# One graph-transformer layer: the second normalisation, its turns and its gate products moved into the steps of the gather stage

**Trace summary.** How to read it: one execution, slowest core, us unless ns; L and a number is a source line. 1 busy time by engine, 2 the same in 40 slices (tenths; PEclk the granted TensorE clock), 3 DMA queues, 4 the chain that set the end, 5 groups by cost and what they waited for, 6 DMA issues and landing times.

```text
span 910.3 us, 16107 instructions
## 1 busy us (share of the span) xinstructions
PE 755.8 (83%) x5098; PEld 690.4 (76%) x5099; DVE 550.3 (60%) x1382; ACT 225.8 (25%) x595; POOL 524.8 (58%) x590
## 2 busy tenths in 40 slices
PE   2689999889999999998999994754699999999800
PEld 2489988788989898898988893753488888888700
DVE  6746656446657466565655534469467777776545
ACT  2701111011212212112212114511233343333300
POOL 1277777777777777777777754100256665656300
PEclk9789999779999999999999898555699999999955
DMA  8574445333333333353333483400022222222176
GB/s 243 180 219 134 132 124 124 102 105 106 104 103 102 104 106 104 102 152 103 104 104 100 153 273 130 145 1 0 29 64 69 75 69 75 69 69 71 46 235 198
DMA packets 62649, 103.05 MB, mean 113 GB/s; under 512 B 14857, under 2 KB 43486, under 8 KB 62467
## 3 DMA queue, kind: packets, MB, share of 16 engines
q0 software_dynamic: 24192, 66.09, 24.4%
q1 hardware_dynamic: 34833, 32.44, 11.5%
q10 hardware_dynamic: 3570, 3.80, 1.3%
HBM read 85.21 MB, written 17.09 MB: 112 GB/s over the span
## 4 chain that ended last, share of the span: by engine, by line
POOL 31%; PE 31%; issue 14%; DVE 12%; DMA 6%; ACT 2%; DVEq 1%; ACTq 1%; SPq 0%; POOLq 0%
POOL e_w L398 31%; PE bank L1153 9%; PE bank L411 6%; PE bank L508 2%; PE bank L960 2%; PE bank L1227 2%; DMA e_w<-xn_rows,c_src 2%; PE bank L1233 2%; DVE aggT_parts L1278 1%; PE bank L954 1%; DVE aggT L1302 1%; PE bank L456 1%; DMA aggT<-expert_results 1%; PE bank L459 1%; PE bank L443 1%
## 5 line engine op out<-in xcount | busy, mean ns | idle before, releaser
L398 POOL DMA_INDIRECT e_w<-xn_rows,c_src x392 | 382.2, 975 | 152.3 <-issue 117.6
L411 PEld LDWEIGHTS bank<-spare,e_w 128*128 128x128 f32 x1568 | 193.3, 199 | 42.4 <-issue 34.7
L411 PE MATMUL bank<-spare,e_w 128*128 128x64 f32 x1568 | 196.4, 280 | 27.8 <-DMA e_w<-xn_rows,c_src 26.2
L563 DVE TENSOR_TENSOR aggT<-aggT,bank 128x128 f32 x98 | 27.9, 285 | 130.9 <-PE bank L411 83.5
L1153 PE MATMUL bank<-xT_parts,aggT_parts 128*128 x224 | 85.1, 390 | 5.4 <-DVE aggT_parts L1281 4.1
L1198 POOL DMA_INDIRECT expert_results<-aggT,to_idx x56 | 56.6, 1011 | 48.9 <-DVE aggT L1292 40.3
L1264 ACT ACTIVATE aggT<-bank,e_b 128x128 f32<-128x128 f32 x224 | 60.9, 384 | 94.4 <-PE bank L1233 94.4
L1183 POOL DMA_INDIRECT aggT<-xn_rows,from_idx x56 | 57.8, 1032 | 31.6 <-POOL from_idx L1179 22.0
L1153 PE MATMUL bank<-mix_w_parts,aggT_parts 128*128 x224 | 74.3, 342 | 0.0
L1281 DVE TENSOR_TENSOR aggT_parts<-aggT,aggT_parts 128x256 fp32r<-128x256 f32 (+1 forms) x112 | 55.2, 493 | 16.5 <-DVE aggT_parts L1278 0.3
L508 PE MATMUL bank<-xT,mix_w 128*128 128x128 f32 x400 | 63.2, 282 | 0.0
(11 more groups left out here) (234 smaller groups left out, 1419.2 us busy)
## 6 DMA issues: line engine op xcount, KB each, us to landing
e_w<-xn_rows,c_src POOLq DMA_INDIRECT x392, 2.8
aggT<-expert_results SPq DMA_DIRECT2D x12, 512.0 KB, 5.7
q_w<-in_L_ffn_W SPq DMA_DIRECT2D x4, 1024.0 KB, 12.5
e_w<-in_L_ffn_W SPq DMA_DIRECT2D x4, 1024.0 KB, 5.7
xn_rows<-e_w SPq DMA_DIRECT2D x5, 640.0 KB, 3.3
q_w<-xn_rows SPq DMA_DIRECT2D x25, 128.0 KB, 2.4
xn_rows<-aggT SPq DMA_DIRECT2D x5, 640.0 KB, 5.8
out<-aggT ACTq DMA_DIRECT2D x6, 512.0 KB, 4.0
```

The lines of the kernel that those rows point to most:

```text
L398: pool.indirect_dma_start(out=ring[c % RING], out_offset=None, in_=xn_rows[:, :], in_offset=bass.IndirectOffsetOnAxis(ap=c_src[:, c:c + 1] ...
L411: ins = pe.matmul(win(g)[:, m * WIN:(m + 1) * WIN], ring[s][:, m * P:(m + 1) * P], onehot[:, g % HOTS, j, :], start=(j == 0 and m == 0), s ...
L563: dve.tensor_tensor(v, v, win(g)[:, 0:KH * WIN].rearrange("p (h n) -> p h n", h=KH), ALU.add).then_inc(S["win_added"], 1)
```

**Starting point.**

- median of 3 runs: 906.84 us (906.51 to 907.17)
- the profiled execution: 912.07 us, span 910.3 us
- busy PE, DVE, ACT, POOL: 83%, 60%, 25%, 58% of the span
- gathers `e_w<-xn_rows` L398 on POOL: 392, 975 ns each, 382.2 us busy, 152.3 us idle before them, of that 117.6 us "issue"
- share of the chain that ended last: POOL L398 31%; PE, all lines, 31%; issue 14%; DVE 12%

**Reference program.**

```python
xn = layernorm(x)
agg = segment_sum(edge_weight[:, None] * xn[src], dst, 3125)        # gather, scale, add
gnn = relu(((1 + eps) * xn + agg) @ w1 + b1) @ w2 + b2
mix = xn + layernorm(relu(concat([xn, msg]) @ W1) @ W2) * g2 + b2    # msg: linear attention of 8 heads, @ Wm, layernorm
x = x + gnn + mix
xf = layernorm(x)                                                    # the second normalisation
logits = xf @ gate_w + gate_b                                        # 8 experts
top2_vals, top2_idx = top_k(softmax(logits), 2)
for e in range(8):
    y = gelu(xf @ W1[e] + b1[e]) @ W2[e] + b2[e]
    out += cw[:, e, None] * y
return x + out
```

**Patch.** The stage between the gather and the router is taken apart. Each tile's mean and variance are formed as soon as it is complete; in the following step ScalarE normalises it, TensorE turns it and multiplies it by the gate weights, and its logits are kept. For the last three tiles (`TAIL`, tiles 22 to 24) this follows the last step. Normalised rows are stored tile by tile. The groups are dealt anew over the steps. The halving of the expert weights is in another order: GpSimd takes two low parts in place of three, VectorE five, two of them at the start of the expert stage. The path for far edges (a branch not taken with these inputs) is adapted and left out here.

```diff
-    STEP_GROUPS = [3, 2, 2, 2] + [3 if n % 4 != 3 else 2 for n in range(NT - 4)] + [2, 2, 1, 1]
+    STEP_GROUPS = [2, 2, 2, 2] + [3 if n % 2 == 0 else 2 for n in range(NT - 5)] + [3, 3, 3, 3, 3]
...
+    def full_at(t):
+        last = t * CH + READY + 2
+        by_group = next((i for i in range(STEPS2) if last < FIRST_GROUP[i] + STEP_GROUPS[i]), STEPS2)
+        return max(t + STAGES - 1, by_group)
+
+    full = [[t for t in range(NT) if full_at(t) == i] for i in range(STEPS2 + 1)]
+    turned = [[]] + full[:STEPS2 - 1]
+    TAIL = full[STEPS2 - 1] + full[STEPS2]
+    ps_n = lambda t: (ps_m2, ps_hid, bank[0])[TAIL.index(t)] if t in TAIL else ps_m2
...
 # TensorE, pe_graph
+        def turn(t):
+            pe.wait_ge(S["n2_ready"], t + 1)
+            for h in range(KH):
+                ins = pe.transpose(ps_n(t)[:, D + h * P:D + (h + 1) * P], xn2(t)[:, h * P:(h + 1) * P], ident[:, :])
+            ins.then_inc(S["n2_T"], 1)
+
+        def score(t):
+            pe.wait_ge(S["n2T_ready"], t + 1)
+            for k in range(KH):
+                ins = pe.matmul(ps_n(t)[:, 0:NE], xn2T[t % 2][:, k * P:(k + 1) * P], gate_w[:, k, :], start=(k == 0), stop=(k == KH - 1))
+            ins.then_inc(S["logit_ready"], 1)
...
             if i >= 4:
                 pe.wait_ge(S["hT_ready"], i - 3)
                 pe.wait_ge(S["m2_free"], i - 3)
+                if turned_by(i) > 0:
+                    pe.wait_ge(S["logit_kept"], turned_by(i))
...
+            for t in turned[i]:
+                pe.wait_ge(S["m2_free"], i - 2)
+                turn(t)
             for g in here[1:2]:
                 pe_group(pe, g)
+            for t in turned[i]:
+                score(t)
...
 # VectorE, dve_graph
             if terms[t] == 2:
                 dve.wait_ge(S[done], count)
-                return dve.bn_stats(stats[:, t, :], row(t))
+                dve_link(dve, dve.bn_stats(stats[:, t, :], row(t)))
+                dve.bn_aggr(mv[:, t, :], stats[:, t, :]).then_inc(S["var_ready"], 1)
+
+        def invert(t):
+            dve.wait_ge(S["std_ready"], 2 * t + 2)
+            dve.reciprocal(inv2[:, t, :], std2[:, t, :]).then_inc(S["inv_ready"], 1)
+
+        def keep_logits(t):
+            dve.wait_ge(S["logit_ready"], t + 1)
+            dve.tensor_tensor(logits[:, t, :], ps_n(t)[:, 0:NE], gate_b[:, :], ALU.add).then_inc(S["logit_kept"], 1)
...
+            for t in turned[i]:
+                invert(t)
             add(here[0])
...
             for g in here[1:2]:
                 add(g)
+            for t in turned[i]:
+                keep_logits(t)
...
 # ScalarE, act_graph
+        def roots(t):
+            act.wait_ge(S["var_ready"], t + 1)
+            act.activation(std2[:, t, 0:1], mv[:, t, 1:2], ACT.Sqrt, bias=epsln[:, 0:1]).then_inc(S["std_ready"], 1)
+            act.wait_ge(S["std_ready"], 2 * t + 1)
+            act.activation(std2[:, t, 1:2], std2[:, t, 0:1], ACT.Copy, scale=-1.0).then_inc(S["std_ready"], 1)
+
+        def normalise(t):
+            act.wait_ge(S["inv_ready"], t + 1)
+            act.activation(shift2[:, t:t + 1], mv[:, t, 0:1], ACT.Copy, scale=inv2[:, t, 1:2]).then_inc(S["shift_ready"], 1)
+            if t >= 3:
+                act.wait_ge(S["n2_T"], t - 2)
+                act.wait_ge(n2_stored[t % 3], 16 * (t // 3))
+            act.wait_ge(S["shift_ready"], t + 1)
+            act.activation(xn2(t), xres[:, t, :], ACT.Identity, scale=inv2[:, t, 0:1], bias=shift2[:, t:t + 1]).then_inc(S["n2_ready"], 1)
+
+        def keep_turned(t):
+            act.wait_ge(S["n2_T"], t + 1)
+            act.activation(xn2T[t % 2], ps_n(t)[:, D:2 * D], ACT.Copy).then_inc(S["n2T_ready"], 1)
...
-    splits = [part_w1(*W1_PIECES[0]), part_w1(*W1_PIECES[1]), part_w1(*W1_PIECES[2]), part_w2(0), part_w1(*W1_PIECES[3]), part_w2(1), part_w2(2)]
-    POOL_LOWS = 3
+    splits = [part_w2(0), part_w1(*W1_PIECES[1]), part_w1(*W1_PIECES[0]), part_w1(*W1_PIECES[2]), part_w1(*W1_PIECES[3]), part_w2(1), part_w2(2)]
+    POOL_LOWS = 2
...
-    def dve_norm(dve): ...      # as the functions above print them: all three go
-    def pe_norm(pe): ...
-    def act_norm(act): ...
...
 # VectorE, dve_experts
-        for i in range(3):
+        take_low(dve, len(splits) - 2)
+        step(0)
+        take_low(dve, len(splits) - 1)
+        for i in range(1, 3):
             step(i)
```

More of the change, by code:

```diff
@@ L145, in graph_layer @@
     kx = eb2[:, D:3 * D]
+    xn2 = lambda t: x_t[t % 3][:, 0:D]
+    xn2T = [eb2[:, (1 + b) * D:(2 + b) * D] for b in range(2)]
     hT = spare[:, 4 * D:6 * D].rearrange("p (h n) -> p h n", n=P)
@@ L158, in g1T @@
         return halves(eb2[:, 6 * D:7 * D] if t < 5 else eb2[:, 4 * D:5 * D] if t == NT - 1 else eb2[:, 3 * D:4 * D])
+    logits = sb("logits", [P, NT, NE])
     ks = sb("ks", [P, KH]); b2sum = sb("b2sum", [P, D])
@@ L368, in graph_layer @@
     FIRST_GROUP = [NT + sum(STEP_GROUPS[:i]) for i in range(STEPS2)]
+    def full_at(t):
[5 more added lines that the diff above has]
+    TAIL = full[STEPS2 - 1] + full[STEPS2]
+    turned_by = lambda i: sum(len(v) for v in turned[:i])
+    assert all(len(v) <= 1 for v in turned) and len(TAIL) <= 3 and not any(turned[:STAGES])
+    ps_n = lambda t: (ps_m2, ps_hid, bank[0])[TAIL.index(t)] if t in TAIL else ps_m2
     def win(g):
@@ L541, in pe_graph @@
         pe_g2(pe, NT - 1)
+        pe.wait_ge(S["m2_free"], NT + 1)
+        pe.wait_ge(S["logit_kept"], TAIL[0])
+        for n, t in enumerate(TAIL):
+            if n == 1:
+                pe.wait_ge(S["hT_ready"], NT)
+            if n == 2:
+                pe.wait_ge(S["mzT_ready"], NT)
+                pe.wait_ge(S["den_ready"], NT)
+            turn(t)
+            if n > 0:
+                score(t - 1)
+        score(NT - 1)
     def dve_graph(dve):
@@ L677, in dve_graph @@
         for t in range(NT - 3, NT):
-            ins = add_g2(t)
-        dve_link(dve, ins)
+            add_g2(t)
+            if t - 1 in TAIL:
+                invert(t - 1)
+        invert(NT - 1)
+        for t in TAIL:
+            keep_logits(t)
+        dve.wait_ge(S["logit_kept"], NT)
     def act_graph(act):
@@ L703, in act_graph @@
                 act.activation(sd2[:, 1:2], mv2[:, 1, 1:2], ACT.Sqrt, bias=epsln[:, 0:1]).then_inc(S["sd2_ready"], 1)
+            for t in turned[i]:
+                normalise(t)
             relu_after(here[0])
@@ L707, in act_graph @@
                 act.activation(hT[:, :, :], ps_hid[:, :].rearrange("p (o n) -> p o n", n=P), ACT.Relu).then_inc(S["hT_ready"], 1)
+            for t in turned[i]:
+                keep_turned(t)
+            if i == STEPS2 - 1:
+                for n in range(2):
+                    take_top(act, n)
             for g in here[1:2]:
@@ L724, in act_graph @@
                 act.activation(den, ps_nd[:, 0:D], ACT.Identity, bias=epsatt[:, 0:1]).then_inc(S["den_ready"], 1)
+            for t in full[i]:
+                roots(t)
+        take_top(act, 2)
         relu(NT - 2)
         relu(NT - 1)
-    for n in ("far_left", "far_free", "far_idx", "far_got", "far_scaled", "far_onehot", "far_sums", "far_added", "again_g1", "again_g1T", "again_g2", "again_row", "again_stats"):
+        for t in TAIL:
+            if t not in full[STEPS2 - 1]:
+                roots(t)
+            normalise(t)
+            if t - 1 in TAIL:
+                keep_turned(t - 1)
+        keep_turned(NT - 1)
+    for n in ("far_left", "far_free", "far_idx", "far_got", "far_scaled", "far_onehot", "far_sums", "far_added", "again_vector", "again_tensor", "again_stored", "stats_final", "std_final"):
         S[n] = sem(n)
@@ L736, in graph_layer @@
     again_T = halves(z2)
+    AGAIN = 4 * NT + 1
+    again_x, again_xT = spare[:, 0:D], spare[:, D:2 * D]
     def pool_far(pool):
@@ L749, in pool_far @@
                                         in_offset=bass.IndirectOffsetOnAxis(ap=idx[:, 0:1], axis=0)).then_inc(S["far_got"], 16)
+            for b in range(3):
+                pool.wait_ge(n2_stored[b], 16 * len(range(b, NT, 3)))
+            with pool.Fori(0, NT) as t:
+                pool.wait_ge(S["again_vector"], t * 3 + (AGAIN + 2))
+                pool.sem_inc(S["pool_past"], 1)
+                pool.dma_start(xn2_rows[ds(t * P, P), :], again_x).then_inc(S["again_stored"], 16)
+            pool.wait_ge(S["again_stored"], 16 * NT)
     def dve_far(dve):
@@ L772, in dve_far, with after, tensor_done @@
                 dve.sem_inc(S["far_free"], 1)
-            dve.sem_inc(S["again_row"], 1)
+            dve.sem_inc(S["again_vector"], 1)
+            def after(n):
+                dve.wait_ge(S["again_vector"], n)
+                dve.sem_inc(S["dve_past"], 1)
+            def tensor_done(n):
+                dve.wait_ge(S["again_tensor"], n)
+                dve.sem_inc(S["dve_past"], 1)
+            a_row = lambda t: xres[:, ds(t, 1), :].rearrange("p a d -> p (a d)")
             with dve.Fori(0, NT) as t:
-                dve.wait_ge(S["again_g1"], t + 1)
```

(129 more changed lines are left out.)

25 lines of the change are left out of this document (9 added, 16 removed).

**Predicted.** GpSimd's gathers were taken to set the pace until 512 us, then TensorE, with a serial stage before the router. Sum: 906.8 - 46.6 (stage) + 5.5 (tail) + 2 (slip) + 2 (low parts) = 869.7, so 870 us; range 861 to 882.

**After the run.**

| | before | changed |
|---|---|---|
| median | 907.0 us (906.51 to 908.78, 4 runs) | 880.19 us (878.2 to 882.69, 4 runs) |
| ratio | | 0.97, 95% interval 0.9678 to 0.9721 |
| the profiled execution | 912.07 us, span 910.3 us | 882.69 us, span 881.1 us |
| chain that ended last | POOL 31%, PE 31%, issue 14%, DVE 12% | PE 46%, POOL 16%, DVE 15%, issue 12% |

The kernel is 26.8 us faster by the medians, 29.2 us by the two profiled spans. The profiled execution of the kernel before, 912.07 us, is 5.1 us above its median, so a few us between its stretches and those of another profile can be chance. First the answer to the earlier trace rows, the timeline of the changed kernel at the end of the gather: start and duration in us, engine, line, operation.

What follows compares the result with a forecast made beforehand.

Steps and rivals of the forecast that it cites:

- the sum: Whole kernel: 906.8 - 46.6 + 5.5 + 2 + 2 = 869.7 us, given as 870 us.
- The stage costs 46.6 us and its tail comes back with 5.5 us: Between gather and router: removing the serial stage saves 46.6 us; the last tile's nine short dependent instructions return 5.5 us.
- The turns and products of 22 tiles, 17 us, fit into TensorE's idle time, and the gather ends 2 us later: Gather stage: 0.77 us a tile, 17 us in all, fits into about 25 us of TensorE idle time; 2 us slip.
- The slip of 2 us: End of the gather: 2 us more allowed as TensorE becomes as full as GpSimd; an uncertain term, more likely erring upwards.
- The new dealing makes TensorE slightly the limit: Gather stage: dealing fewer groups to the middle steps puts TensorE slightly ahead of GpSimd as the limit.
- Two low parts at the start of the expert stage cost 2 us: Start of the expert stage: two more low parts on VectorE, 1.93 us each, half hidden by row-gather waits: 2 us.
- Everything behind the logits but those 2 us stays as it was: Router, expert stage and last stage: the sum has no term there except 2 us for VectorE's two low parts.

**Why the prediction was right, and where it missed.**

The main cause of the measured outcome: the separate stage between the gather and the router is gone. It took 46.6 us from the last tile's statistics to the last logits and takes 6.3 us now, and the work that moved into the gather did not visibly lengthen it. The prediction, 870 us with a range of 861 to 882, had the direction and this mechanism right; the time of 880.2 us lies near the upper end of the range, 10.5 us above the sum.

- *The stage costs 46.6 us and its tail comes back with 5.5 us.* Nearly: the tail is 6.3 us, so the term was 0.8 us too small. What the prediction did not see is that the stage was dear for a second reason. By an estimate from the trace before, about 7 of the 46.6 us were two VectorE operations held by GpSimd, which subtracted there to form low parts of the expert weights: one of 25 columns took 3.13 us, one of 256 columns 4.41 us where the next eleven took 0.40 us each. To move only these subtractions was not tried.
- *The turns and products of 22 tiles, 17 us, fit into TensorE's idle time, and the gather ends 2 us later.* The mechanism is right, shown by the trace: TensorE's idle time from 300 to 520 us fell from 14.3 to 0.5 us. The work was over-priced. It is 13 us, because 0.77 us a tile came from durations, in which neighbours overlap; from start to start it is 0.6 us. TensorE's waits for gathered rows from 150 to 520 us fell by 14.6 us (19.6 to 5.0), a little more than the work added. The slip of 2 us is neither seen nor excluded: the gather ended 1.4 us earlier in the changed kernel's profile, and 1.8 to 3.3 us earlier in four others that leave the gather as it is there, but the one profile of the kernel before is of an execution 5.1 us above its median. There is little room left: with the turns and products done twice the kernel took 888.8 us, 8.6 us more.
- *The new dealing makes TensorE slightly the limit.* It makes the two level. TensorE is idle for 0.5 of these 220 us, but of the profiles with this gather stage three have the chain of waits on TensorE from between 175 and 226 us on, but for single gathers later, and two (two more low parts by GpSimd; 30 idle instructions behind the expert loop) have it on the gathers until 535 us. With the groups dealt as before the change and all else changed, TensorE was idle for 3.3 us and the chain stood on the gathers until 391 us. For the time it made no difference: that kernel took 880.06 us.
- *Two low parts at the start of the expert stage cost 2 us.* The size is right: 1.8 us in the profile, and with these two given to GpSimd the start was 1.9 us shorter. The price behind it was misread. A low part takes VectorE 2.3 us in the timeline; the 1.93 us of the prediction are the piece of one that the chain of waits names. The kernel with the two on GpSimd still took 886.4 us, because its two subtractions held up VectorE in the router for 8 us.
- *Everything behind the logits but those 2 us stays as it was.* This was assumed without a word, and it is the step that failed. The rest of the program gave back another 10.6 us: 7.3 in the expert loop, 1.2 in the router, 2.1 in the last stage. That this is nearly the whole distance of 10.5 us from the sum is in part chance: the slip of 2 us in the sum that the profiles do not show, the longer tail and the long profile before set each other off.

About 5 of the 7.3 us are not work at all. The expert loop of VectorE is unchanged, but 0.2 us was added to each of its turns (passes of the loop body) between one turn's last instruction and the next turn's first add (this gap is 1.14 us in place of 0.93). In the kernel before TensorE and VectorE were nearly level in the loop, with TensorE idle for 1.2 of 147 us; in the changed kernel VectorE sets the pace at 7.65 us a turn, and TensorE is idle for 5.6 of 145 us. It is a matter of where the loop lies in VectorE's instruction stream. With 30 semaphore increments ahead of it, which do no work, the gap was 0.93 us, a turn 7.44 us and the kernel 875.0 us; with the same 30 behind the loop it was 879.3 us and nothing in the loop had moved; with a single one ahead of it the delay of 0.1 us moved from behind the first register load to before it. Two more kernels that shift the work in time and leave the number of VectorE's instructions ahead of the loop as it is (two low parts by GpSimd, each replaced by an increment; turns and products of the tiles twice on TensorE) keep the gap of 1.14 us. So 5.2 us by the medians are shown to be this, and 23 turns of 0.21 us make 4.8 us. On the fetching of instructions, the Trainium skill ("Runtime: NRT & Kernel Launch", Instruction fetch mechanics) says that it goes in blocks of 16 KiB or 256 instructions, that crossing a boundary is mostly hidden, and that a taken branch out of the two resident blocks stalls. A boundary inside the loop agrees with the runs; that it is one of these blocks no run here shows. The two delays that came and went together are 0.10 us behind the load and 0.09 us within the loop statement.

The other 2 us in the loop stand in the traces too, though no run tests them. Four casts of VectorE belong to a turn. In the kernel before they take 1.35 us together or less in the 14 short turns of the steady part (7.30 to 7.36 us) and 1.47 us in the turns of 7.44 us, and with 30 increments ahead of the loop 1.47 us in nearly every turn; 14 times 0.13 us are 1.8 us. The difference is one cast that takes 0.48 us while GpSimd works on a row gather (708.40 us, beside a gather from 707.67 to 708.80) and 0.29 us where the gather is just over (796.86 us, gather until 796.87). What sets this phase is open.

In the router 1.1 of the 1.2 us lie ahead of its second reduction, which starts 2.6 us after the last logits in the kernel before and 3.7 us after them in the changed one. There VectorE does a low part of 2.29 us from 565.24 us, and the reduction starts as that ends, 1.0 us after the exponentials of ScalarE that it needs. In the new order one low part has moved from the removed stage into the router, a term that the prediction did not have. In the last stage the 2.1 us are about 1 us in the other profiles (45.6 to 45.9 us against 44.7); the changed kernel's profile ends on one load of 13.76 us, and what caused it was not tried.

**What to carry to other kernels.**

A serial stage whose pieces are ready one by one can vanish into a stage where its engine waits now and then: compare the engine's idle time there with the price of the work taken from start to start, and add the tail of the last piece. When instructions are added or removed ahead of a short loop, look at the gap between the loop's turns before and after, for the shift alone cost 0.2 us a turn here; some idle instructions ahead of the loop test it at once (30 took it away here, one did not). GpSimd is no free helper for element-wise work beside a chain on VectorE: look for VectorE operations that last ten times their usual time before a stage is called serial.

**What the runs showed of the hardware that was not expected.**

- The same loop on VectorE costs 0.93 or 1.14 us between turns, by its place in the instruction stream alone. With one instruction more ahead of it, 0.1 of the extra 0.2 us stood one instruction earlier.
- VectorE operations on two SBUF operands, 0.37 us each without GpSimd, lasted 4.16 and 4.54 us while GpSimd did subtractions of 4.55 and 4.61 us; a reduction with one operand was not held. In the kernel before, an operation on 25 columns lasted 3.13 us and one on 256 columns 4.41 us (the next eleven 0.40 us) beside such subtractions, each until 0.05 to 0.14 us after one ended. The Trainium skill ("SBUF — State Buffer", SBUF: two separate sides) calls the port pair that the two share "an exclusive lock, not a bandwidth split"; these rows agree.
